# Mixture-of-experts kernel: the expert output weighed by ScalarE, hl waited for at the head of down, the first tile kept in a register, a 64-row matmul widened to 128 rows

**Profile.** One profiled execution on the slowest core, in us unless ns is written; L12 is line 12 of the kernel. 1 busy time (PEld: TensorE's weight loads), 2 busy tenths in 40 slices (PEclk: granted clock), 3 DMA queues, 4 the chain that ended last, 5 costly groups with the idle time before them and its releaser, 6 DMA issues. The chain is left out here.

```text
span 2239.7 us, 51025 instructions
## 1 busy us (share of the span) xinstructions
PE 2145.6 (96%) x11667; PEld 1860.3 (83%) x11668; DVE 1200.0 (54%) x2321; ACT 926.8 (41%) x1924; POOL 1061.3 (47%) x1152
## 2 busy tenths in 40 slices
PE   7899999999989999999999999999999999999997
PEld 6787777777778888888888888888888888888886
DVE  6888432233345555556555555555555555555554
ACT  3334111121244444455444444444444444444443
POOL 5777770000034544554555544555554454555544
PEclk9999999999999999999999999999999999999998
DMA  6344221111356666656665656656666666665654
GB/s 233 116 139 134 61 81 56 56 56 66 135 156 154 175 150 173 152 151 193 155 154 151 178 140 152 177 152 153 164 174 156 184 164 155 168 177 149 179 130 70
DMA packets 122630, 320.26 MB, mean 143 GB/s; under 512 B 20529, under 2 KB 29489, under 8 KB 121394
## 3 DMA queue, kind: packets, MB, share of 16 engines
q0 software_dynamic: 57648, 123.18, 27.2%
q1 hardware_dynamic: 64962, 196.82, 26.5%
HBM read 234.80 MB, written 85.66 MB: 143 GB/s over the span
## 5 line engine op out<-in xcount | busy, mean ns | idle before, releaser
L933 POOL DMA_INDIRECT out_dram<-eo,idxd x224 | 495.3, 2211 | 567.6 <-DVE eo L1023 381.0
L1023 DVE TENSOR_SCALAR eo<-o_ps,wT 128x512 f32 (+1 forms) x223 | 167.5, 751 | 399.9 <-DMA out_dram<-eo,idxd 242.1
L111 PE MATMUL g_ps<-wh,xgh 128*128 128x352 f32 x892 | 326.9, 367 | 49.2 <-DVE hl L1046 29.3
L1029 DVE TENSOR_TENSOR wl<-w_raw,wh x512 | 351.6, 718 | 10.9 <-ACT wh L983 9.9
L983 ACT CAST wh<-w_raw x512 | 302.6, 644 | 58.6 <-issue 41.8
L917 POOL DMA_INDIRECT xs<-H_rows,idxc x225 | 227.6, 1012 | 199.3 <-POOL idxc L914 188.7
L987 ACT ACTIVATE gs<-g_ps 128x352 f32<-128x352 f32 x223 | 103.6, 465 | 473.9 <-PE u_ps L113 473.9
L113 PE MATMUL u_ps<-wh,xgl 128*128 128x352 f32 x892 | 288.3, 323 | 0.0
L113 PE MATMUL g_ps<-wh,xgl 128*128 128x352 f32 x892 | 288.3, 323 | 0.0
L112 PE MATMUL g_ps<-wl,xgh 128*128 128x352 f32 x892 | 288.3, 323 | 0.0
L112 PE MATMUL u_ps<-wl,xgh 128*128 128x352 f32 x892 | 288.2, 323 | 0.0
(11 more groups left out here) (205 smaller groups left out, 3991.7 us busy)
## 6 DMA issues: line engine op xcount, KB each, us to landing
w_raw<-wE_dram SPq DMA_DIRECT2D x256, 544.0 KB, 4.7
xraw<-xT_dram SPq DMA_DIRECT2D x16, 512.0 KB
H_rows<-H_s SPq DMA_DIRECT2D x16, 512.0 KB
H_cols<-HT_s SPq DMA_DIRECT2D x16, 512.0 KB, 3.9
wt_raw<-H_cols SPq DMA_DIRECT2D x8, 1024.0 KB
xraw<-xn_dram SPq DMA_DIRECT2D x32, 256.0 KB
out_dram<-xraw SPq DMA_DIRECT2D x32, 256.0 KB, 2.0
xs<-H_rows,idxc POOLq DMA_INDIRECT x225, 4.3
```

The lines of the kernel that those rows point to most:

```text
L111: nc.tensor.matmul(out_, lh, rh, start=first, stop=False)
L933: pool.indirect_dma_start(out=out, out_offset=bass.IndirectOffsetOnAxis(ap=idxd[par][:], axis=0), in_=eo[:, par * D:(par + 1) * D], in_off ...
L1029: dve.tensor_tensor(wl16[:, q % (2 * NCH), :], raw16[:, q % (2 * NCH), :], wh16[:, q % (2 * NCH), :], ALU.subtract).then_inc(wl_ready, 1)
```

**Old kernel.**

| | before |
|---|---|
| time, median of 3 | 2249.05 us |
| profiled execution | 2241.89 us, span 2239.7 us |
| TensorE matmul busy | 2145.6 us (96%) |
| VectorE, ScalarE, GpSimd busy | 1200.0, 926.8, 1061.3 us |
| VectorE, weighing (eo from o_ps), 223 times | 167.5 us, 751 ns each |
| VectorE, low halves of the weights (wl), 512 times | 351.6 us, 718 ns each |
| ScalarE, high halves of the weights (wh), 512 times | 302.6 us |
| ScalarE idle before silu, 222 waits for the gate and up matmuls | 473.9 us, longest 3.3 us |
| granted TensorE clock | 0.99 of full speed |

**Computes.**

```python
H = x @ W.T + ((x @ A[idx].T) @ Bm[idx].T) * scalings[idx]      # 4096 tokens x 512
scores = softmax(H @ gate_w.T)                                  # 64 experts
topk_w, topk_idx = top_k(scores, 6); topk_w /= topk_w.sum(-1)
# tokens gathered by expert, at most 2 * 384 of them each
eo = (silu(buf @ w_gate.T) * (buf @ w_up.T)) @ w_down.T         # F = 352
y = scatter_add(eo * weight)
out = x + y + (silu(H @ sh_gate.T) * (H @ sh_up.T)) @ sh_down.T # FS = 704
```

**Patch.** In the expert part the weighing moves from VectorE to ScalarE, behind the copy of h into hh and ahead of the splits of the next weights; eo_ready starts one higher, because TensorE now waits on it. TensorE waits for hl at the head of down instead of in the third quarter of gate and up, and there also for the weighing of the tile before. The first tile of an expert pair is carried in a register and no longer loaded from bnd in each turn. In the shared expert the last matmul of down reads 128 rows of smh and shdl instead of 64; a memset by GpSimd fills the other 64 rows of shdl's last chunk with zeros.

```diff
--- before.py
+++ after.py
@@ -384,6 +384,10 @@
                         pool.wait_ge(sh_hi, n + 1)
                         pool.tensor_tensor(lo, piece, hi, ALU.subtract).then_inc(sh_lo, 1)
 
+                    pool.wait_ge(sh_lo, len(shared_pieces))
+                    pool.memset(shdl[HALF:P, 5, :].bitcast(f32), 0.0).then_inc(sh_lo, 1)
+                    pool.wait_ge(sh_lo, len(shared_pieces) + 1)
+
                     pool.wait_ge(slot_padded, 16 * (NCOL // P))
 
                     def scatter(b, par, turn):
@@ -834,8 +838,7 @@
                                 else:
 
                                     nc.tensor.matmul(so_ps[i % 2][:], smh[:, f, t], shdh[:, f, :], start=False, stop=False)
-                                    last = nc.tensor.matmul(so_ps[i % 2][:], smh[0:HALF, f, t], shdl[0:HALF, f, :],
-                                                            start=False, stop=True)
+                                    last = nc.tensor.matmul(so_ps[i % 2][:], smh[:, f, t], shdl[:, f, :], start=False, stop=True)
                             last.then_inc(so_done, 1)
                         if first:
 
@@ -848,7 +851,7 @@
 
                     over_batches(pe, slot)
 
-                    pe.wait_ge(sh_lo, len(shared_pieces))
+                    pe.wait_ge(sh_lo, len(shared_pieces) + 1)
                     over_groups(pe, group)
 
 
@@ -928,7 +931,7 @@
                         pool.wait_ge(idxd_ready, s + 1)
 
                         wait_added(pool, first)
-                        pool.wait_ge(eo_ready, s + 1)
+                        pool.wait_ge(eo_ready, s + 2)
                         hold(pool, "pool")
                         pool.indirect_dma_start(out=out, out_offset=bass.IndirectOffsetOnAxis(ap=idxd[par][:], axis=0),
                                                 in_=eo[:, par * D:(par + 1) * D], in_offset=None,
@@ -954,6 +957,7 @@
                 @block.scalar
                 def _(act):
                     total = tiles(act)
+                    act.sem_inc(eo_ready, 1)
 
                     def rows_hi(g):
                         act.wait_ge(tx_done, g + 1)
@@ -981,6 +985,15 @@
                             act.wait_ge(d_done, (word >> 20) + g)
                         with act.Fori(qb, (word >> 10) & 1023) as q:
                             act.copy(wh16[:, q % (2 * NCH), :], raw16[:, q % (2 * NCH), :]).then_inc(wh_ready, 1)
+
+                    def weigh(g, early=False):
+                        col = field(act, g, T_COL, 0, NCOL * NCOL - 1) & (NCOL - 1)
+                        act.wait_ge(d_done, g + 2)
+                        if not early:
+
+                            wait_added(act, g - 1)
+                        act.activation(eo[:, bass.ds((g & 1) * D, D)], o_ps[:], ACT.Copy,
+                                       scale=wT[:, bass.ds(col, 1)]).then_inc(eo_ready, 1)
 
                     def slot(g, last=False):
                         act.wait_ge(gu_done, g + 1)
@@ -992,15 +1005,23 @@
                         act.wait_ge(th_done, g + 1)
                         act.copy(hh[:, 0:2 * P], ht_ps[:, 0:2 * P])
                         act.copy(hh[0:96, 2 * P:3 * P], ht_ps[0:96, 2 * P:3 * P]).then_inc(hh_ready, 1)
+                        if not (isinstance(g, int) and g == 0):
+                            weigh(g - 1, isinstance(g, int))
                         if not last:
 
                             split_weights(g + 1, word, False)
 
                     split_weights(0, field(act, 0, T_WORD, 0, (1 << 21) - 1), True)
-                    slot(0)
-                    with act.Fori(1, total - 1) as g:
+                    for g in range(3):
                         slot(g)
-                    slot(last_tile(act), True)
+                    with act.Fori(3, total - 1) as g:
+                        slot(g)
+                    last = last_tile(act)
+                    slot(last, True)
+                    weigh(last)
+
+                    act.wait_ge(eo_ready, total + 1)
+                    act.sem_inc(eo_ready, 1)
 
                 @block.vector
                 def _(dve):
@@ -1012,16 +1033,6 @@
                         dve.tensor_tensor(xgl[:], xt_ps[:], xgh[:], ALU.subtract).then_inc(xgl_ready, 1)
 
                     rows_lo(0)
-
-                    def weigh(g, early=False):
-
-                        col = field(dve, g, T_COL, 0, NCOL * NCOL - 1) & (NCOL - 1)
-                        dve.wait_ge(d_done, g + 2)
-                        if not early:
-
-                            wait_added(dve, g - 1)
-                        dve.tensor_scalar(eo[:, bass.ds((g & 1) * D, D)], o_ps[:], wT[:, bass.ds(col, 1)], None,
-                                          ALU.mult).then_inc(eo_ready, 1)
 
                     def split_weights(word):
                         with dve.Fori(word & 1023, (word >> 10) & 1023) as q:
@@ -1039,8 +1050,6 @@
 
                             dve.wait_ge(xgl_ready, g + 1)
                             dve.sem_inc(xgl_ready, 1)
-                        if not (isinstance(g, int) and g == 0):
-                            weigh(g - 1, isinstance(g, int))
                         dve.wait_ge(hh_ready, g + 1)
                         dve.tensor_tensor(hl[:, 0:2 * P], ht_ps[:, 0:2 * P], hh[:, 0:2 * P], ALU.subtract)
                         dve.tensor_tensor(hl[0:96, 2 * P:3 * P], ht_ps[0:96, 2 * P:3 * P], hh[0:96, 2 * P:3 * P],
@@ -1049,16 +1058,10 @@
                             split_weights(word)
 
                     split_weights(field(dve, 0, T_WORD, 0, (1 << 21) - 1))
-                    for g in range(3):
+                    slot(0)
+                    with dve.Fori(1, total - 1) as g:
                         slot(g)
-                    with dve.Fori(3, total - 1) as g:
-                        slot(g)
-                    last = last_tile(dve)
-                    slot(last, last=True)
-                    weigh(last)
-
-                    dve.wait_ge(eo_ready, total)
-                    dve.sem_inc(eo_ready, 1)
+                    slot(last_tile(dve), last=True)
 
                 @block.tensor
                 def _(pe):
@@ -1069,6 +1072,10 @@
                         last.then_inc(tx_done, 1)
 
                     def down(g, par, last_tile=False):
+
+                        pe.wait_ge(hl_ready, g + 1)
+                        if not (isinstance(g, int) and g == 0):
+                            pe.wait_ge(eo_ready, g + 1)
                         for n, (f0, fw) in enumerate(FC):
                             o = par * WROW + DN0 + n * D
                             if n == 2 and not last_tile:
@@ -1085,8 +1092,6 @@
 
                     def gate_up(g, par, first):
                         for k in range(KD):
-                            if k == 2 and not first:
-                                pe.wait_ge(hl_ready, g)
                             if k == 3:
                                 pe.wait_ge(xg_ready, g + 1)
                             for o, dst in ((0, g_ps), (F, u_ps)):
@@ -1124,12 +1129,11 @@
                     pe.wait_ge(xg_loaded, 16)
                     transpose_rows(0)
                     pe.wait_ge(xgl_ready, 1)
-                    expert(1, 1, expert(0, 0, 0, True))
+                    first_tile = pe.alloc_register("first_tile")
+                    pe.reg_mov(first_tile, expert(1, 1, expert(0, 0, 0, True)))
                     with pe.Fori(1, E // 2) as i:
-                        g0 = pe.value_load(bnd[0:1, bass.ds(2 * i - 1, 1)], min_val=1, max_val=E * CT)
-                        expert(2 * i + 1, 1, expert(2 * i, 0, g0))
+                        pe.reg_mov(first_tile, expert(2 * i + 1, 1, expert(2 * i, 0, pe.snap(first_tile))))
                     last = last_tile(pe)
-                    pe.wait_ge(hl_ready, last + 1)
                     down(last, 1, True)
```

**After the run.** The edit saved 3.3% of the run time.

The changed kernel takes 2168.65 us (median of 4 runs, 2166.40 to 2172.52), against 2247.71 us for the kernel before in the same comparison (2228.69 to 2249.66): ratio 0.9668, 95% interval 0.9614 to 0.9723. The profiled executions are 2241.89 and 2167.33 us, 74.6 us apart; their spans differ by 74.1 us. It is faster, as forecast, by more than forecast: 2168.65 lies under the range of 2184 to 2215.

The account below looks back on a forecast made before the run. The prediction took TensorE, busy 96% of the span, as the bound. It summed 29.3 + 5 + 12 + 12.8 - 7 = 52 us off 2249.05, giving 2197 us, range 2184 to 2215.

Parts of the forecast that it names:

- The wait for hl: Expert tiles, middle of gate and up: TensorE's listed wait for hl, 29.3 us in 72 waits, taken as gone.
- slow restarts: TensorE matmuls that restart slowly behind a wait: some 5 us more saved.
- The load: Outer loop's 31 turns, loading the first tile's number: 12 of 14.6 us of TensorE issue time saved.
- The 64-row matmul: Shared expert's last matmuls: 128 rows save 0.40 us in each of 32 row blocks, 12.8 us on TensorE.
- late splits: Expert tiles: weighing delays ScalarE's splits about 1 us, VectorE's halves end about when hm is due; 7 us lost.
- three chunks just fit and four run late: ScalarE's splits before silu: 1.55 us idle with three chunks absorbs about 1 us more; four-chunk tiles run late.
- The feared slowdown: Scatter's completion holds ScalarE's weighing, delaying silu, hm and xgl 0.3 us net in nearly all 222 tiles: 2257 us; slower 0.03.

**Why the prediction fell short: the wait was larger than its row, and the weighing on ScalarE costs more.**

**The main cause.** The gain comes from TensorE no longer waiting for hl in the middle of gate and up. VectorE used to weigh the last tile's output in front of hl, so that hl came too late: the longest step at that wait was 0.93 us, where 0.16 is normal. In the trace of before the two steps there took 0.660 us a tile on the mean, and 0.318 in the trace after; over 212 tiles that is 72 us. The runs show the same: with VectorE weighing and all else of the change in place, moving the wait from gate and up to the head of down alone takes the kernel from 2217.99 to 2133.73 us.

**Where it acts: right.** TensorE sets the time. All three gains forecast (hl, the load, the 64-row matmul) are there, and so is the cost forecast, behind ScalarE's splits. What failed were three terms of the sum.

**The wait for hl: the mis-sized term.** It was put at 29.3 us from the list of the matmuls' waits, and 5 for slow restarts, 34 us in all; it is 72 us. The list counts from the end of a matmul's record, and that is 0.32 us long while the next one normally starts after 0.16. So each row leaves out 0.16 us of the loss, and none of the 72 listed is shorter than 0.15 us: a wait was listed only where TensorE lost more than 0.31 us. In the trace of before the step at the wait was over 0.26 us in 127 of 212 tiles. The 72 us are 41 in the steps of the 72 listed waits, 12 in steps that are not listed, and 19 in the steps just behind, the slow restarts. In the kernel with the old wait and the old weighing one such step took 0.80 us for 0.16, and its row said 0.48 idle. The Trainium skill has the reason in Perfetto Trace Analysis, Tensor Engine Instruction (MATMUL, LD_WEIGHTS): the profile's end of a matmul is estimated from its size and a delay of SBUF, so it is a model and no measurement. The trace fits that: nearly all records of the 352-column matmuls are 0.32 us long, though they follow each other every 0.16 us.

The right size stood in the trace of before all the same, in the waits of the weight loads (PEld) of the same matmuls:

```profile
PEld g_ps L111 <- DVE hl L1046: 73.1, 151, 0.9
...
PEld g_ps L111 <- issue: 22.3, 31, 0.8
```

A weight load's record is 0.19 us long, so little is hidden behind it. In every trace with such a wait these rows come within 5 us of the loss by steps: 73.1 for 72 us of hl and 22.3 for 22 us of the load before the change, 33.7 for 29 us of hm after it, 83.7 for 81 us of hl with the weighing and the wait both put back. They are not a loss by themselves: the trace after also has 21.8 us of loads waiting for xgl, which hardly shows in the steps.

**The load: the same error, smaller.** 12 us were forecast of the 14.6 listed, and the load is worth 20: its 31 steps took 0.96 us each on the mean where 0.25 is normal, 0.7 us lost each, of which the list had 0.5. With the load put back alone the changed kernel took 2189.30 us against 2168.65.

**The 64-row matmul: right.** 12.8 us were forecast, from starts and not from durations; the expert part began 12.8 us sooner, and with the 64 rows put back alone the kernel took 2180.37 us, 11.7 us more.

**What came back: right in kind, four times too small.** 7 us were put on late splits; it is 29 us in the steps of down, and 35 us in the time (30 by the ratios to the kernel before): with the weighing put back on VectorE and all else of the change kept, the kernel took 2133.73 us. ScalarE starts the splits of the next weights 1.47 us after hh (median) instead of 0.26 us, so 1.2 us later, where about 1 us had been assumed: 0.69 us of weighing and 0.68 us idle in front of it. VectorE can only follow with its halves, and hm stands behind them. The forecast was that three chunks just fit and four run late. Measured, two fit (6.746 us a tile against 6.726 with VectorE weighing), three cost 0.39 us a tile (7.125 against 6.733, 60 tiles) and four 0.99 (7.717 against 6.727, 6 tiles). The 60 tiles with three chunks are what the term left out: 24 of the 32 us that the 212 tiles lose. The slack was read in the kernel before, 1.55 us ahead of silu with three chunks, less the 1 us; but the change also makes the tiles 0.3 us shorter (7.175 to 6.880). In a tile of the kernel after, two chunks left 0.65 us ahead of silu, and a third takes 0.54: an estimate of 0.1 us of slack, where 0.5 had been reckoned.

**The corrected sum.** Over 212 tiles 72 + 20 - 29 = 63 us, and 12.8 us for the 64 rows, make 76 us; the spans of the two traces differ by 74.1 us. The medians differ by 79 us, but the runs of the kernel before went from 2228.69 to 2249.66 us, and in two later comparisons its median was 2239.27 and 2237.84 us, which would make it about 70. The forecast of 52 us is too small by any of these.

**What the change's parts are worth beside each other.** The moved weighing and the moved wait cure the same late hl. With the register and the 128 rows kept and neither moved, the kernel took 2217.99 us. With the weighing alone moved to ScalarE it took 2166.35 us, the same as with both moved; with the wait alone moved, 2133.73 us. So, once the wait has moved, moving the weighing is a loss of 35 us. The feared slowdown, ScalarE held by the scatter's completion inside the weighing so that silu comes late in nearly all tiles, did not come: only 3 of the 223 weighings had more than 0.75 us idle in front of them, and the tiles with two chunks, two thirds of all, are within 0.02 us as short as without it.

**What to carry to other kernels.**

Size a TensorE wait by the distance between starts at that place, against the same step elsewhere, and not by the idle time listed for the matmuls; short waits in every tile can be missing from it altogether. The rows of the weight loads in the same list are the quick check. When something is late, first try to ask for it later: moving the wait cost nothing here, while moving the work to another engine puts it in front of whatever that engine feeds. Look at the tiles with the most work on that engine, not at the mean of its idle time.

**What the runs showed of the hardware.**

- A semaphore wait that is already met costs TensorE nothing visible: the step was 0.161 us in 204 of 212 tiles with it, and 0.161 without.
- Loading one number into a TensorE register at the head of the outer loop cost 0.7 us a turn; carried in a register, the same turn shows no gap (0.248 us a step in the kernel with VectorE weighing). The other load of each expert, from the same table but between the gate and up matmuls and the transposes, costs nothing: no step there is over 0.17 us.
- One 64-row matmul among 128-row ones costs 0.38 to 0.40 us more than a 128-row one in its place, and a full matmul's step is 0.23 us. A 96-row matmul costs no more than a full one.
- The weighing of a 128x512 tile out of PSUM takes 690 ns on ScalarE and 751 ns on VectorE, so ScalarE runs it slightly faster; the loss comes from what waits behind it and behind the 0.68 us idle in front of it.
